# Attention rounds: the next batch's first scores and shift moved to the end of a round, gated rows and a transpose reordered

**Trace summary.** The page is one execution under the profiler, slowest core; times in us unless marked ns, Lnnn a source line. Parts: engine busy times, 40 slices in busy tenths (PEclk is TensorE's granted clock), DMA queues, the critical chain, the costliest instruction groups (busy, mean ns, idle before and its releaser), DMA issues. The chain is left out here.

```text
span 3632.2 us, 48241 instructions
## 1 busy us (share of the span) xinstructions
PE 3150.7 (87%) x13336; PEld 1885.9 (52%) x13337; DVE 2455.1 (68%) x4161; ACT 964.7 (27%) x2103; POOL 1930.7 (53%) x1966
## 2 busy tenths in 40 slices
PE   7999969999999999999588988898104999999992
PEld 6888824444444444444355555555102666666661
DVE  5888879999999999999377777777311222322226
ACT  5888800000000000000255555555000111111111
POOL 4666678888888888888233333332374222222220
PEclk9999989999999999999799999999557999999996
DMA  3555531211211211211211222111473332323336
GB/s 119 182 171 170 173 112 61 93 58 58 78 58 58 95 58 58 78 58 53 75 57 50 60 60 57 54 55 33 134 208 104 45 46 45 45 45 45 46 45 195
DMA packets 264553, 299.31 MB, mean 82 GB/s; under 512 B 71616, under 2 KB 241984, under 8 KB 260416
## 3 DMA queue, kind: packets, MB, share of 16 engines
q1 hardware_dynamic: 217024, 238.90, 21.7%
q0 software_dynamic: 25728, 34.75, 5.7%
q10 hardware_dynamic: 21760, 25.17, 2.0%
HBM read 153.64 MB, written 145.10 MB: 82 GB/s over the span
## 5 line engine op out<-in xcount | busy, mean ns | idle before, releaser
L797 POOL TENSOR_TENSOR sc_z<-sc_ou,sc_coef 128x512 f32<-128x512 f32 x510 | 538.3, 1055 | 187.3 <-DVE sc_ou L813 187.3
L863 PE MATMUL sc_state<-sc_z,nident 128*128 128x512 f32 x1020 | 544.6, 616 | 40.8 <-POOL sc_z L797 40.1
L776 POOL TENSOR_TENSOR sc_x<-sc_coef 128x512 f32<-128x512 f32 x512 | 540.3, 1055 | 10.3 <-DMA sc_coef<-coef_d 10.3
L863 PE MATMUL sc_state<-sc_x,ident 128*128 128x512 f32 x1024 | 525.0, 595 | 19.1 <-POOL sc_x L776 18.9
L1780 POOL DMA_INDIRECT x_d<-e_y,e_to x136 | 211.2, 1553 | 596.4 <-ACT e_y L1761 574.6
L813 DVE TENSOR_REDUCE sc_ou<-sc_prod 128x64 f32<-128x1024 f32 x510 | 486.5, 954 | 17.5
L1795 DVE COPY e_h_t<-e_ht_p 128x512 f32<-128x512 f32 x136 | 94.0, 691 | 418.5 <-PE e_ht_p L1726 418.5
L863 PEld LDWEIGHTS sc_state<-sc_z,nident 128*128 128x128 f32 x1020 | 174.1, 188 | 359.0 <-POOL sc_z L797 290.8
L914 ACT COPY sc_ou<-sc_o_p 128x128 f32<-128x128 f32 x64 | 13.9, 269 | 1258.7 <-PE sc_o_p L868 1258.7
L846 DVE TENSOR_TENSOR sc_prod<-sc_state,sc_coef 128x1024 f32<-128x1024 f32 x256 | 312.7, 1221 | 48.9 <-DMA o_d<-sc_ou 16.2
L868 PEld LDWEIGHTS sc_o_p<-sc_r_prod,ident 128*128 128x128 f32 x1024 | 194.5, 190 | 212.3 <-issue 208.4
(11 more groups left out here) (235 smaller groups left out, 5500.0 us busy)
## 6 DMA issues: line engine op xcount, KB each, us to landing
coef_d<-coef SPq DMA_DIRECT2D x64, 768.0 KB, 4.4
sc_coef<-coef_d SPq DMA_DIRECT2D x32, 1536.0 KB, 6.2
xs_d<-zero SPq DMA_DIRECT2D x17, 1032.0 KB, 11.3
e_x<-xs_d SPq DMA_DIRECT2D x136, 128.0 KB, 2.1
bg_in<-bg_d SPq DMA_DIRECT2D x32, 512.0 KB, 3.9
sx_row<-x_d SPq DMA_DIRECT2D x64, 256.0 KB, 3.2
x_in<-in_x_dram SPq DMA_DIRECT2D x32, 256.0 KB, 5.2
bg_d<-gate SPq DMA_DIRECT2D x64, 128.0 KB, 1.7
```

Of the source, the lines that this page charges most:

```text
L776: ins = pool.tensor_tensor(wide(x[:, r % 2, h]), by_i(coef[:, slot(r, V_)].rearrange("p (h f i) -> p h f i", h=HQ, f=2)[:, :, h]), by_j(co ...
L797: pool.tensor_tensor(wide(z[:, h]), by_i(ou[:, U_AT, :, h]), by_j(coef[:, slot(r, B_)]), ALU.mult).then_inc(z_ok[h], 1)
L863: return pe.matmul(state[h][:], weights[:], src, start=start, stop=True, skip_group_check=True)
```

**Old kernel.**

| | us |
|---|---|
| median of three runs | 3634.86 |
| the profiled execution | 3634.21 |
| its span | 3632.2 |
| TensorE busy in the span | 3150.7 (87%) |
| VectorE busy | 2455.1 (68%) |
| GpSimd busy | 1930.7 (53%) |
| ScalarE busy | 964.7 (27%) |
| first and last score product start | 1779.3, 2536.8 |

**Computes.**

```python
o_flat = ((o - mu) * rsqrt(var + EPS)) * gn_weight + gn_bias      # per head
x1 = layernorm(x + ((o_flat + bonus) * g) @ W_o)

qh = x1 @ Wq + bq; kh = ctx @ Wk + bk; vh = ctx @ Wv + bv         # 16 heads of 16
scores = einsum('bhqd,bhkd->bhqk', qh, kh) / 4
attn = softmax(scores)
x2 = layernorm(x1 + einsum('bhqk,bhkd->bhqd', attn, vh) @ Wo + bo)
logits = x2 @ moe_router
```

**Modification.** The product of queries and keys for unit 0 and its shift leave the start of a round and go to the end of the round before: for TensorE between the second and third group of the last transposes, for VectorE behind the normalisation of `x2`. VectorE computes the gated rows `zz` ahead of shift 3. TensorE turns `x2` behind the first half of the values instead of first of all, and takes score units 1 and 2 at other places. ScalarE swaps the exponential of unit 1 with the copy of the logits. One wait (`lg_ok`, j - 4), which a later one covers, is dropped.

```diff
                 def round_(j, par, g, a, b, c, r):        # TensorE
-                    if r:
-                        wait(pe, "x2", j - 3)
-                        turn(c_p, x2).then_inc(S["x2t"], 1)
                     if a:
                         wait(pe, "z", j)
                         wait(pe, "q_ok", j - 1)
                         turn(a_p, zz).then_inc(S["zt"], 1)
-                    if b:
-                        scores(j - 2, par, 0)
                     if c:
                         values(j, 1 - par, 0)
+                    if r:
+                        wait(pe, "x2", j - 3)
+                        turn(c_p, x2).then_inc(S["x2t"], 1)
+                    if b:
+                        scores(j - 2, par, 1)
                     if a:
                         wait(pe, "zt_ok", j)
                         times(a_p, z_t, w_o, C).then_inc(S["y"], 1)
-                    if b:
-                        scores(j - 2, par, 1)
                     if r:
                         wait(pe, "x2t_ok", j - 3)
                         times(c_p, x2_t, router, NE).then_inc(S["lg"], 1)
                     if c:
                         values(j, 1 - par, 1)
+                    if b:
+                        scores(j - 2, par, 2)
                     if a:
-                        wait(pe, "lg_ok", j - 4)
                         wait(pe, "ld_ctx", j * 16)
...
                         pe.transpose(c_p[:, 0:LKV], ctx_in[:], ident[0:LKV, 0:LKV]).then_inc(S["ctx"], 1)
                     if b:
-                        scores(j - 2, par, 2)
                         turn_probs(j - 2, 0, range(0, 2))
...
                     if a:
                         queries(j)
                     if b:
-                        turn_probs(j - 2, 1, range(SG))
+                        turn_probs(j - 2, 1, range(0, 2))
+                    if a:
+                        scores(j - 1, 1 - par, 0)
+                    if b:
+                        turn_probs(j - 2, 1, range(2, 4))
...
                 def round_(j, par, g, a, b, c, r):        # ScalarE
...
+                    if b:
+                        exp(j - 2, 0, 1)
                     if r:
                         wait(act, "lg", j - 3)
                         act.copy(logits[...], c_p[:, 0:TT * NE]).then_inc(S["lg_ok"], 1)
-                    if b:
-                        exp(j - 2, 0, 1)
...
                 def round_(j, par, g, a, b, c, r):        # VectorE
...
                         dve.tensor_reduce(mu[:], src, AX.X, ALU.add).then_inc(S["mu"], 1)
-                    if b:
-                        shift(j - 2, 0)
-                    if g:
                         wait(dve, "mu", j + 1)
...
-                    if b:
-                        shift(j - 2, 3)
                     if g:
                         wait(dve, "rs", j + 1)
                         wait(dve, "zt", j)
                         dve.tensor_tensor(heads(zz[:]), heads(oc[:]), over(rs[:]), ALU.mult).then_inc(S["zz"], 1)
+                    if b:
+                        shift(j - 2, 3)
...
                         normalise("n2", x2, y2, "rstd2", "x2", j - 2)
+                    if a:
+                        shift(j - 1, 0)
```

**Effect.** Faster: a run takes 2.2% less time than it did.

| | before | after |
|---|---|---|
| median, us | 3636.09 (four runs beside those of after) | 3555.31 (3551.01 to 3559.84, four runs) |
| span of the profiled run, us | 3632.2 | 3553.5 |
| one steady attention round, us | 24.11 | 21.55 |
| TensorE idle in it, us | 2.47 | 0.61 |
| TensorE busy in it, us | 21.64 | 20.93 |

The ratio after to before is 0.9778, with a 95% interval of 0.9761 to 0.9795: the kernel is 81 us, or 2.2%, faster. A round is measured here from one turn (transpose) of the context rows on TensorE to the next; the mean of the steady rounds is given, and "idle" is the sum of the gaps between TensorE's instructions in it. TensorE overlaps one matmul with the next, and the profile models their ends, so its busy time holds some waiting too.

A forecast was written before the change was run, and what follows sets the result against it. TensorE was taken as the bound; 1.1 us of idle plus 0.5 us of waits, less under 0.2 us of new waits, gave 1.5 us a round. Over 30 rounds: 3634.9 - 45 = 3590 us, 8 in 10 between 3570 and 3620.

The forecast's parts named there:

- at most 2.4 us a round can be won: Steady attention rounds: TensorE, busy 179.77 of 200 us, bounds, so at most 20 us of 200 can go.
- the hole of 1.1 us: TensorE's 1.09 us idle between the halves of the last transposes, awaiting ScalarE's first probabilities; the early score product fills it.
- GpSimd's chain: GpSimd's work on the gated rows: ends some 2 us earlier, so the 4.6 us wait in 200 goes.
- the visible 0.5 us of waits: TensorE's waits on the gated rows `zz` and normalised rows `x2`: 0.5 us a round expected to go.
- turning the normalised rows behind the values helps a little: On TensorE, the later turn of `x2` removes the small wait on these rows.
- a wait of about 1 us ahead of shift 2: New VectorE wait for scores, about 1 us, called harmless because VectorE isn't the bound.
- the wait for copies between the first transposes: TensorE's wait for copied probabilities, part of 13.2 us in 200, claimed to stay.
- 1.5 us a round is the sum: Steady rounds: 1.1 us idle and 0.5 us waits go, under 0.2 us new waits come; 45 us over 30 rounds.
- The range: Whole kernel's forecast time: 8 in 10 between 3570 and 3620 us.
- the first rounds give little: First and last attention rounds: claimed to give little, so the gain was counted over 30 steady rounds.

**Why the prediction was wrong.**

**Measured cause.** The kernel went from 3636.1 to 3555.3 us, 2.56 us in each steady one of its 32 attention rounds. Before, a loop over three engines set the round: gated rows on VectorE, GpSimd's gate, their turn on TensorE with score unit 0, values and output product behind it, score unit 1, then shifts 1, 2 and 3 on VectorE up to the next gated rows; 24.14 us by the trace, with no slack. The change shortens this path at three places, and added one after another these give the whole gain. First, the gated rows are written ahead of shift 3, with the normalised rows turned later: the kernel before took 3610.2 us with this instead of 3634.4 us. Shift 3 takes 2.3 us, but only 1.3 us come out, as GpSimd is still at the masked keys, and the moved turn takes 0.4 us back. Second, with score unit 0 and its shift moved to the end of the old round as well, it took 3580.4 us. Third, with score unit 1 ahead of the output product, and unit 2 ahead of the turn of the context, it took 3555.3 us. 24, 30 and 25 us make 79 us against a before of 3634.4 us. Unit 1 carries the third part: put back behind the output product, with ScalarE's logits' copy ahead of its exponential again, it cost 24 us (3579.5 us). At the end the path through GpSimd and TensorE's own queue are within some 0.1 us of each other, and no run tells which of them bounds the changed kernel.

**That TensorE's queue sets the rounds, and at most 2.4 us a round can be won.** Wrong twice. TensorE's 90% busy was read as the bound, but what closed the round was the loop; a wait of only 0.6 us for the gated rows on TensorE was its mark. And busy time was taken as fixed: it fell from 21.64 to 20.93 us a round with the same products, so 2.56 us were won and 0.61 us of idle time are still there.

**That the early score product fills the hole of 1.1 us.** Right: 1.09 us of idle time there became 0.22 us, the wait for the queries. Moved alone, the product and its shift brought 31 us (3603.1 us); the round fell by 0.99 us, the length of the product.

**That the gated rows ahead of the last shift end GpSimd's chain some 2 us earlier and take the wait on them away.** Right in mechanism, wrong in both sizes. The chain ends 1.3 us earlier, not 2 us, as the masked keys stand ahead of the gated rows on GpSimd. And the gain was taken from the visible 0.5 us of waits; with these rows late the changed kernel took 3593.5 us, 38 us or 1.2 us a round more, since TensorE's wait for them is 1.4 us once the score product is out of the loop.

**That turning the normalised rows behind the values helps a little.** Not borne out: with this turn back at the start the kernel took 3545.1 us, not more than 3555.3 us. The new place lies on the path to the keys, and a round is 0.15 us longer by it.

**That a wait of about 1 us ahead of shift 2 appears and is harmless.** Right in size, 0.87 us. That it is harmless is not shown, and the trace speaks against it: score unit 2 is what VectorE waits for on the path that now closes the round. The kernel with unit 2 alone at its old place was not run. With unit 1 back as well, where this wait is gone, the place of unit 2 didn't show in the time (3580.4 and 3579.5 us).

**That the wait for copies between the first transposes stays, and 1.5 us a round is the sum.** This is the step that failed. The sum had no term for score unit 1 ahead of the output product. With that move VectorE starts shift 1 and all behind it earlier: the keys come 0.75 us earlier in the round, the wait for copies is halved (0.49 to 0.24 us), and the second output product starts on time. It is worth 24 us. What the sum did name measured 54 us (with score units 1 and 2 at their old places the changed kernel took 3580.4 us against 3634.4 us) where it gave 45. That this came out near has luck in it: the sum was made of TensorE's idle time, which did fall by 1.61 us a round there, but it was not what set the round. The range allowed for a gain of 65 us at most, 20 us over that sum, and the missing term alone is 24.

**That the first rounds give little.** They gave as much as the others: 8.5 us in the first three.

**What to carry to other kernels.**

In a software-pipelined round, find the loop before counting idle time: take one event, follow its releasers across the engines until the same event of the next round, and see which work in each engine's queue lies on that path. A piece that merely stands in the way of the path's next step can be worth its full length, even where the visible wait is a fraction of it, until another path takes over: the score product of 1.0 us brought 0.99 us a round, the shift of 2.3 us only 1.3 us, as another engine had work of its own ahead. And whatever is moved lands somewhere: ask whether its new place lies on the path. A busy engine's sum is an upper estimate of its need, not a floor, and a move that brings a producer forward by one slot can be a third of the gain of a change that is described by its other parts.

**What the runs showed of the hardware.**

```profile
2131.72 0.14 PEld L1166 LDWEIGHTS c_p<-ident,ctx_in 120*128 120x128 f32 x1 [0.70 <-issue]
...
2131.77 0.90 PEld L1109 LDWEIGHTS pt_p<-ident,pr 128*120 128x120 f32 x8
```

Moving the gated rows made two engines slower at once. `zz` on VectorE took 0.80 us instead of 0.68 us, and GpSimd's pair for `k_own` 2.38 us instead of 1.93 us, where they now overlap; with the gated rows late again both were back, 0.68 and 1.93 us. This is seen and not traced to its cause.
